# Edge loop of a graph layer: two TensorE signals per step for five, and edge weights and column numbers in PSUM

## What was changed

- `coef` is no longer a tile of SBUF. Its 20 columns lie in PSUM, in columns 384 to 403 of the bank `ps3` that the group's scatter uses (`coef_ps`). The 40 column numbers are copied once to columns 404 to 443 of both banks (`iota_ps`), and `hots` reads them there.
- TensorE signals twice in a step: `turn_heads` on the last matmul of `project`, `turn_hid` and `scores`, `turn_sums` on the last of `scatter` and `turn_z`. Step k is the (k+1)th of the first and the (k+3)th of the second; the waits on the other engines name these counts.
- As the scatter into a bank and DVE's accesses to `coef_ps` and `iota_ps` of that bank may not run at once, `norms(g)` waits for the step that holds `scatter(g-2)`. `weigh` loses that wait.
- `hots(k-1)` at the end of DVE's step becomes `hots(k-3)` behind `inverses(k-3)`.

```diff
-        coef = sb(loop, "coef", [128, 2, TG, 5])
+        def coef_ps(s):
+            return ps3[:, s, 384:384 + TG * 5].rearrange("p (t k) -> p t k", k=5)
+        def iota_ps(s):
+            return ps3[:, s, 404:404 + WIN]
...
     # GpSimd, gather
-                staged, free = count(pool, RING * i + o + 1), count(pool, RING * i + o - RING + 1)
+                staged, free = count(pool, RING * i + o + 1), count(pool, RING * i + o - RING + 7)
...
-                    pool.wait_ge(main.scattered, free)
+                    pool.wait_ge(main.turn_sums, free)
...
     # TensorE
+            def ends_with(signal, *parts):
+                last = [mm for mm in parts if mm is not None][-1:]
+                for mm in last:
+                    mm.then_inc(signal, 1)
...
             def step(i, k):
-                project(i, k)
-                turn_hid(i, k - 1)
-                scores(i, k - 2)
-                scatter(i, k - 4)
-                turn_z(i, k + 2)
+                ends_with(main.turn_heads, project(i, k), turn_hid(i, k - 1), scores(i, k - 2))
+                ends_with(main.turn_sums, scatter(i, k - 4), turn_z(i, k + 2))
...
     # ScalarE: copy_z, outs, copy_hid
-                act.wait_ge(main.zt_ps, RING * i + o + 1)
+                act.wait_ge(main.turn_sums, RING * i + o + 1)
-                    act.wait_ge(main.f_ps, RING * i + o - 1)
+                    act.wait_ge(main.turn_heads, RING * i + o - 1)
...
-                act.wait_ge(main.f_ps, RING * i + o + 1)
+                act.wait_ge(main.turn_heads, RING * i + o + 1)
...
-                if not isinstance(i, int) or o >= 2:
-                    act.wait_ge(main.hid_ps, RING * i + o - 1)
...
-                act.wait_ge(main.hid_ps, RING * i + o + 1)
-                if not isinstance(i, int) or o >= 2:
-                    act.wait_ge(main.scores, RING * i + o - 1)
+                act.wait_ge(main.turn_heads, RING * i + o + 2)
...
     # DVE: maxima, hots, norms, the coefficients, weigh, add
-                dve.wait_ge(main.scores, RING * i + o + 1)
+                dve.wait_ge(main.turn_heads, RING * i + o + 3)
...
-                dve.tensor_tensor(hot[:, o % 2, :, :], iota_w[:, :].unsqueeze(1).to_broadcast([128, TG, WIN]), loc,
+                dve.tensor_tensor(hot[:, o % 2, :, :], iota_ps(o % 2).unsqueeze(1).to_broadcast([128, TG, WIN]), loc,
...
                 dve.wait_ge(main.exp, g + 1)
+                if not isinstance(i, int) or o >= 2:
+                    dve.wait_ge(main.turn_sums, g + 5)
...
-                dve.reciprocal(coef[:, o % 2, :, 4], norm[:, :]).then_inc(main.norm, 1)
+                dve.reciprocal(coef_ps(o % 2)[:, :, 4], norm[:, :]).then_inc(main.norm, 1)
...
-                dve.tensor_tensor(coef[:, o % 2, :, 3], e0[:, o % 2, :, M], coef[:, o % 2, :, 4],
+                dve.tensor_tensor(coef_ps(o % 2)[:, :, 3], e0[:, o % 2, :, M], coef_ps(o % 2)[:, :, 4],
...
-                return dve.tensor_tensor(coef[:, s, :, 0:3], edge_r[:, bass.ds(TG * g, TG), :],
-                                         coef[:, s, :, 3].unsqueeze(2).to_broadcast([128, TG, 3]), ALU.mult)
+                return dve.tensor_tensor(coef_ps(s)[:, :, 0:3], edge_r[:, bass.ds(TG * g, TG), :],
+                                         coef_ps(s)[:, :, 3].unsqueeze(2).to_broadcast([128, TG, 3]), ALU.mult)
...
-                if not isinstance(i, int) or o >= 2:
-                    dve.wait_ge(main.scattered, g - 1)
                 dve.wait_ge(main.hot, g + 1)
...
                                          hot[:, s, :, :].unsqueeze(2).to_broadcast([128, TG, 5, WIN]),
-                                         coef[:, s, :, :].unsqueeze(3).to_broadcast([128, TG, 5, WIN]), ALU.mult)
+                                         coef_ps(s).unsqueeze(3).to_broadcast([128, TG, 5, WIN]), ALU.mult)
...
-                dve.wait_ge(main.scattered, g + 1)
+                dve.wait_ge(main.turn_sums, g + 7)
...
     # DVE, once, in kv_sums
                 dve.wait_ge(rows_ready, 1)
+                for c in (0, 1):
+                    dve.tensor_copy(iota_ps(c), iota_w[:, :])
...
     # DVE, step
                 inverses(i, k - 3)
+                hots(i, k - 3)
                 add(i, k - 5)
...
                 messages(i, k - 2)
-                hots(i, k - 1)
```

More of the change, by code:

```diff
@@ L320, in __init__ @@
                 (s.idx, s.prod, s.dot, s.zt_ps, s.zt_sb, s.f_ps, s.o0, s.hid, s.hid_ps, s.hid_t, s.scores, s.neg_top,
-                 s.exp, s.hot, s.norm, s.coef, s.eo, s.sel, s.scattered, s.added) = (
+                 s.exp, s.hot, s.norm, s.coef, s.eo, s.sel, s.scattered, s.added, s.turn_heads, s.turn_sums) = (
                     sem(tag + n) for n in ("idx", "prod", "dot", "zt_ps", "zt_sb", "f_ps", "o0", "hid", "hid_ps", "hid_t",
                                            "scores", "neg_top", "exp", "hot", "norm", "coef", "eo", "sel", "scattered",
-                                           "added"))
+                                           "added", "turn_heads", "turn_sums"))
         main, wide = GroupSems("", RING), GroupSems("wide_", 1)
@@ L708, in turn_z @@
                     pe.wait_ge(main.zt_sb, RING * i + o)
-                turn_z_mm(s).then_inc(main.zt_ps, 1)
+                return turn_z_mm(s)
             def turn_z_mm(s):
@@ L723, in project @@
                     pe.wait_ge(main.o0, RING * i + o - 1)
-                project_mm(s).then_inc(main.f_ps, 1)
+                return project_mm(s)
             def project_mm(s):
@@ L739, in turn_hid @@
                 mix_rows(mix_tile(i, o - 1))
-                turn_hid_mm(o % 2).then_inc(main.hid_ps, 1)
+                return turn_hid_mm(o % 2)
             def mix_rows(tile):
@@ L771, in scores @@
                 turn_mix(mix_tile(i, o + 2), o % 2)
-                scores_mm(o % 2).then_inc(main.scores, 1)
+                return scores_mm(o % 2)
             def scores_mm(s):
@@ L791, in scatter @@
                     pe.wait_ge(kv_ready, 1)
-                scatter_mm(s, r).then_inc(main.scattered, 1)
+                return scatter_mm(s, r)
             def scatter_mm(s, r):
@@ L1647, in _ @@
                     dve.wait_ge(wide.norm, 3 * g + 1)
-                    dve.reciprocal(coef[:, 0, :, 4], norm[:, :]).then_inc(wide.norm, 1)
+                    dve.reciprocal(coef_ps(0)[:, :, 4], norm[:, :]).then_inc(wide.norm, 1)
                     dve.wait_ge(wide.norm, 3 * g + 2)
-                    dve.tensor_tensor(coef[:, 0, :, 3], e0[:, 0, :, M], coef[:, 0, :, 4], ALU.mult).then_inc(wide.norm, 1)
+                    dve.tensor_tensor(coef_ps(0)[:, :, 3], e0[:, 0, :, M], coef_ps(0)[:, :, 4], ALU.mult).then_inc(wide.norm, 1)
                     dve.wait_ge(wide.norm, 3 * g + 3)
```

## The computation

```
xn = layernorm(x)
# graph part, per edge: 64 scalar and 64x3 vector features of the source node, a 3-vector per edge
r   = edge_vector / |edge_vector|;  sh1 = sqrt(3) * r
h   = lin_hidden(tensor_product(lin_src(xn[src]), sh1))
sc  = leaky_relu(h0) @ lin_scalar / 8
act = softmax(concat(sc, zeros(192)))          # 64 scores and 192 zeros
msg = act * tensor_product(h, sh1)
gnn = xn + segment_sum(msg, dst)
# mixing part: linear attention over all nodes, 8 heads of 32; k and v are normed and scaled per head
mix = q @ (k^T v / N) + xn
x   = x + gnn + mix
# expert part: top 2 of 8 experts of 256 -> 1024 -> 256 with gelu, on layernorm(x)
x   = x + experts(layernorm(x))
```

## Baseline

| | |
|---|---|
| median of three runs | 1213.27 us (1210.62 to 1219.56) |
| profiled execution | 1208.62 us, span 1206.9 us |
| busy TensorE, DVE, ScalarE, GpSimd | 1059.3, 771.8, 619.5, 682.7 us |
| mean granted TensorE clock | 0.959 |
| gathers of the edge loop | 416 of 1115 ns mean on GpSimd, 463.7 us |
| `sel`, `prod`, dots on DVE | 104 each of 982, 961 and 953 ns |

### Its profile

One profiled execution on the slowest core, in us unless ns is written; L12 is line 12 of the kernel. 1 busy time (PEld: TensorE's weight loads), 2 busy tenths in 40 slices (PEclk: granted clock), 3 DMA queues, 4 the chain that ended last, 5 costly groups with the idle time before them and its releaser, 6 DMA issues.

```text
span 1206.9 us, 27179 instructions
## 1 busy us (share of the span) xinstructions
PE 1059.3 (88%) x8001; PEld 997.9 (83%) x8002; DVE 771.8 (64%) x1940; ACT 619.5 (51%) x1948; POOL 682.7 (57%) x700
## 2 busy tenths in 40 slices
PE   1368999999999989999889797699999999999993
PEld 1368988898898888898879795599999999999992
DVE  6888988988888889898787466623333333333330
ACT  3348545454555545555444582265566555656650
POOL 2575777777777777777772320234444444454431
PEclk8588999999999999999999897899999999999997
DMA  6532333333333333333231135185222222222224
GB/s 165 151 96 62 97 96 97 104 106 98 100 103 102 97 98 106 98 104 98 87 91 34 35 120 194 67 304 177 35 37 37 39 35 35 35 35 36 38 32 119
DMA packets 47379, 108.52 MB, mean 90 GB/s; under 512 B 13814, under 2 KB 24871, under 8 KB 45160
## 3 DMA queue, kind: packets, MB, share of 16 engines
q0 software_dynamic: 30720, 69.24, 22.9%
q1 hardware_dynamic: 16308, 37.47, 9.5%
q10 hardware_dynamic: 308, 1.28, 0.3%
HBM read 90.88 MB, written 20.27 MB: 92 GB/s over the span
## 4 chain that ended last, share of the span: by engine, by line
PE 46%; POOL 17%; issue 14%; DVE 9%; DMA 7%; ACT 4%; DVEq 2%; SPq 1%; POOLq 0%; ACTq 0%
PE ps L950 17%; POOL xg L549 16%; PE ps L964 16%; DMA xg<-xn_rows,idx_st 5%; PE ps L800 4%; ACT e L1104 1%; PE ps L853 1%; PE ps L934 1%; PE ps L849 1%; PE ps L728 1%; DVEq L1544 1%; DMA x_sb<-in_x 1%; PE ps L878 1%; DVE prod L1424 1%; DVE xg L1432 1%
## 5 line engine op out<-in xcount | busy, mean ns | idle before, releaser
L549 POOL DMA_INDIRECT xg<-xn_rows,idx_st x416 | 463.7, 1115 | 170.2 <-issue 124.7
L800 PE MATMUL ps<-sel,xg 128*128 128x120 f32 x2496 | 299.1, 276 | 3.6 <-issue 2.4
L800 PEld LDWEIGHTS ps<-sel,xg 128*128 128x128 f32 x2496 | 286.7, 192 | 10.5 <-issue 9.3
L1104 ACT ACTIVATE e<-ps,neg_top 128x65 f32<-128x65 f32 x416 | 125.4, 316 | 198.3 <-DVE neg_top L1445 198.3
L950 PEld LDWEIGHTS ps<-xst,w_st 128*128 128x128 f32 x1792 | 210.1, 193 | 5.6 <-issue 2.8
L950 PE MATMUL ps<-xst,w_st 128*128 128x128 f32 x1792 | 210.6, 276 | 2.3 <-ACT ht_sb L1259 1.7
L1259 ACT ACTIVATE ht_sb<-ps,b_cur 128x128 f32<-128x128 f32 x448 | 127.9, 369 | 163.5 <-PE ps L950 163.5
L964 PE MATMUL ps<-w_sb,ht_sb 128*128 x896 | 202.8, 379 | 0.8 <-DVE y_sb L1836 0.8
L619 POOL DMA_INDIRECT sum_rows<-y_sb,put_st x56 | 108.6, 1939 | 145.5 <-DVE y_sb L1839 135.1
L964 PEld LDWEIGHTS ps<-w_sb,ht_sb 128*128 128x128 f32 x896 | 166.7, 191 | 21.5 <-issue 1.2
L1836 DVE TENSOR_TENSOR y_sb<-ps,b_bc 128x256 f32<-128x256 f32 x56 | 23.8, 424 | 184.2 <-PE ps L964 180.9
(11 more groups left out here) (270 smaller groups left out, 1364.7 us busy)
## 6 DMA issues: line engine op xcount, KB each, us to landing
w_sb<-in_L_ffn_W SPq DMA_DIRECT2D x16, 1024.0 KB, 6.8
xg<-xn_rows,idx_st POOLq DMA_INDIRECT x416, 2.8
x_sb<-in_x SPq DMA_DIRECT2D x5, 560.0 KB
xn_rows<-xn_sb SPq DMA_DIRECT2D x5, 560.0 KB
xn_t<-xn_rows SPq DMA_DIRECT2D x25, 112.0 KB
expert_in_rows<-xf_sb SPq DMA_DIRECT2D x12, 224.0 KB
sum_rows<-x_sb SPq DMA_DIRECT2D x12, 224.0 KB
out<-sum_rows SPq DMA_DIRECT2D x3, 560.0 KB
```

The costliest lines, as they stand in the source:

```text
L549: pool.indirect_dma_start(xg[:, s, tt, M:M + D], None, xn_dram, bass.IndirectOffsetOnAxis(ap=idx_st[:, s, tt:tt + 1], axis=0)).then_inc(ma ...
L800: mm = pe.matmul(ps3[:, s, col:col + n], xg[:, r, tt, lhs0:lhs0 + 128], sel[:, s, lo:lo + n], start=(tt == 0), stop=(tt == TG - 1))
L1104: ins = act.activation(e0[:, s, tt, :], score_ps(s)[:, tt * (M + 1):(tt + 1) * (M + 1)], ACT.Exp, bias=neg_top[:, s, tt:tt + 1], accum_out ...
```

## Measured

The edit saved 4.4% of the run time.

The changed kernel takes 1162.17 us (median of 10 runs, 1159.26 to 1166.51); the kernel before, over its 10 runs beside them, 1216.09. The ratio is 0.9559 with a 95% interval of 0.9537 to 0.9581: 4.4% faster. The profiled execution has a span of 1159.3 us, 47.6 under the 1206.9 of before.

The account below looks back on a forecast made before the run. GpSimd's gathers, held up by DVE instructions with two SBUF inputs, were taken to bound the edge loop. Gain 43 us, other parts 0: 1208.6 less 43 is 1165.6, plus 4.65 to the median, 1170 us; range 1158 to 1192.

Parts of the forecast that it names:

- GpSimd bounds the loop: Edge loop, 159.27 to 645.39 us: GpSimd, busy 379.2 us with gathers and 103.0 between them, sets the pace, not TensorE.
- TensorE's estimated 4.91 us a step: Edge loop: TensorE's matmul records at its well-fed early rate would need 4.91 us a step, against 5.65 measured.
- The surplus comes from two SBUF inputs, 39.3 us of it from `sel`: Gathers starting inside two-SBUF-input DVE instructions pause: 39.3 us extra in `sel`, 12.5 in products, 2.0 in the `x_sb` addition.
- rival E: In `sel`: the pause hangs on its length or writing, gathers still pause, gain under 12 us, near 1210 us; chance 0.08.
- The gain is 43 us, between 39.3 and 48.0: Edge loop: at least `sel`'s 39.3 us go, at most DVE's 48.0 us of waiting for rows; the middle taken.
- The sum against the median: Whole kernel: profiled 1208.6 less 43 is 1165.6; the median of three runs stood 4.65 higher, so 1170 us.
- PSUM costs DVE nothing: DVE's readers of PSUM: no added time, from 3 us of gain to a loss of 0.32 us a step.
- rivals C and D: DVE reading PSUM: C, overlap lost, 1192 us, chance 0.10; D, `sel`'s repeated reads at half rate, 1245 us, chance 0.07.
- The merged signals cost and bring nothing: TensorE's two signals for five: 0 gained, 0 lost; ScalarE's `hid` copy some 0.2 us late, covered.
- `hot` moves at cost 0: DVE's step: same instruction behind the inverse, maxima, `sel` and messages 0.24 us later, next products no later; cost 0.
- Rival B: Edge loop: gathers drift into products and messages, 13 us given back, gain 26, 1187 us; chance 0.17.

## Looking back

### Why the prediction was right, and where its steps were off

The forecast was 1170 us in a range of 1158 to 1192; 1162.17 were measured.

- *GpSimd bounds the loop.* Shown by the run with three gathers, 59 us less with every other engine's work unchanged, and by the changed kernel, which moves the same bytes. TensorE's estimated 4.91 us a step was close too: with three gathers the changed kernel takes 4.95.
- *The surplus comes from two SBUF inputs, 39.3 us of it from `sel`.* Shown. All 78 gathers inside `sel` take 0.95 after. `sel` is as long as before (977 ns) and still writes SBUF, which excludes rival E, and with its coefficients alone back in SBUF they are slow again. The Trainium skill (SBUF — State Buffer, the section Who interferes with whom) has the rule: a DVE instruction with two SBUF inputs contends with a GpSimd instruction that reads SBUF, over a shared port pair that is locked exclusively. For GpSimd the trace agrees: every slow gather ends 0.81 to 0.83 us behind the end of the DVE instruction in which it began. For DVE it shows little: a gather is running when about half of the `sel` of the kernel before start, and none of these takes over 1.00 us.
- *The gain is 43 us, between 39.3 and 48.0.* The stretch gave 46.6, inside the bounds and nearer the upper end: 5.11 us a step for 5.15. It did not come about as summed. In the stretch the gathers' surplus fell by 38.2 us, a little under the 39.3 named as the least, since the products kept 11.1 of 12.5 and the messages added 4.3. Most of the rest, about 7.5 us, is the head start of six gathers from ahead of 159.3 us, a term that the sum put at nothing. That two misses of opposite sign meet between the bounds is partly luck.
- *The sum against the median.* 1170 lies 8.1 us above the 1162.17. Of these 4.6 are the gain, 47.6 between the spans in place of 43. The other 3.5 are the distance from profiled execution to median: the sum carried over the 4.65 of the kernel before, and the changed kernel has 1.1. The kernel before has 7.5 over ten runs, which is why the medians differ by 53.9. Between two profiled executions of the kernel before the gathers account for 3.5 of 4.1 us; whether they account for the rest of the distance to the median stays open.
- *PSUM costs DVE nothing.* Shown by the rows; rivals C and D are out. The 62 more cycles for a PSUM source that follow from the Trainium skill (VectorE: DVE Perf Modes, the section on the TRN2 errata) are not seen: at the same place `hot` takes 306 ns with its column numbers in PSUM and 306 with them in SBUF. The measurement decides.
- *The merged signals cost and bring nothing.* Shown from both sides to within 0.3%: 1162.6 us with five signals and PSUM, 1214.6 with two alone. ScalarE's wait for the scores was forecast at 0.2 us in three of ten steps and came four times, 0.9 us in all.
- *`hot` moves at cost 0.* Wrongly argued. I followed DVE and TensorE and not GpSimd, whose gathers meet `sel` and the products at another moment. With `sel`'s inputs in SBUF the move alone costs 28 us (1242.8 against 1214.6). With `sel` reading PSUM the gathers inside it cost nothing wherever they start, which would spare the changed kernel most of this, but no run has its operands in PSUM and `hot` at the old place. The new place was not the best either: one behind the vector weights gave 7 us more.
- *Rival B* (collisions move, 13 us given back) came true in its small part: the messages cost 4.3 us where I had put 0.03 us a step, 2.6.

### What to carry to other kernels

An engine that looks half idle can be the bound: add up its busy time and its "issue" gaps in the stage at hand, and compare the mean of its instruction with its median. Where a GpSimd DMA's mean lies above its median, list the DVE instruction inside which each slow one starts. In this kernel these were the ones with two SBUF inputs, and moving one small operand to PSUM freed the longest of them. Before DVE instructions are reordered, ask whom they hold up, not only who waits for them, and watch the instruction queue when a loop's code grows.

### What the runs showed of the hardware that I had not expected

- The place of one 0.32 us instruction moved the whole kernel by 28 us, by shifting the moment at which gathers met `sel` (61.7 us of surplus in 80 gathers, 0.77 each, for 0.48 in 86) and the products (24.1 us for 12.6).
- Ten waits and two copies added to a loop of ten steps brought a stall of 4.0 to 4.7 us in each turn, 30 us in all, with packets of the instruction queue inside it. Without the waits, and with the copies, it was gone.
- A scalar_tensor_tensor that reads one SBUF tile twice held gathers up as the tensor_tensors did: 13 of them by 2.4 us together.
- VectorE read a coefficient 40 times in a row from PSUM at full rate: 800 elements in 977 ns.
